# Scratch activations beside a grouped Silu, the Silu cut in two, and a PE step moved ahead at group borders

## The chip, the core and the metric

The kernel runs on one core of one Trainium2 chip. The metric is the device time of one execution in microseconds, the median of several runs. Engines: PE is TensorE (matrix products and transposes), DVE is VectorE, ACT is ScalarE, POOL is GpSimd, SP issues plain DMAs. Each engine executes its own instructions strictly in the order in which they are written, and semaphores order the engines against one another.

## The reference, cut to what matters

```python
xn = layernorm(x)                                # x: 8 sequences x 1024 tokens x 128
x = x + mamba2(xn, ...) + moe_ffn(xn, ...)

# mamba2, per sequence
zxbcdt = layernorm(xn) @ W_in.T                  # z 256, xBC 512, dt 4
conv = conv_b + sum(xp[:, k:k+l] * conv_w[:, k] for k in range(4))
xBC = conv * sigmoid(conv)                       # Silu of x (256), B (128), C (128)
...                                              # scan over chunks: states, Y_diag, Y_off
y = (Y + xs * D) * (z * sigmoid(z))              # Silu of the gate
y = y * rsqrt(mean(y * y) + eps) * rms_w
out = x + y @ W_out.T
```

The second branch is a mixture of 8 experts with the best 2 of each token. It is computed after the scan, and the change does not touch it.

## The kernel before, in words

After a preparation (normalisation, transposes, routing, decays) comes the scan. The 8 sequences of 1024 tokens are worked in chunks of 128 tokens, 64 chunks in all; a chunk is number `j` (0 to 7) of sequence `b`, and `nn = 8b + j`. Four chunks make a group of 512 tokens (16 groups), and `q = j % 4` is the place of a chunk in its group. Sequences 0 and 7 are written out; sequences 1 to 6 run in a hardware loop on every engine (`over_sequences`), so their semaphore waits compare against a value held in a register.

While the chunks of one group are scanned, the next group is projected into the other half of `act`:

- PE `project` (L705 to L714) makes six tiles of 128 channels x 512 tokens, two in each of the chunks q = 0, 1, 2. ACT `keep_proj` (L498) takes each out of bank 0, and `tap0` (L505) multiplies it with the last convolution tap.
- DVE `other_taps` (L990) adds the other three taps of the four convolution tiles, 12 instructions spread over q = 0, 1, 2 by the table FILL. The first stands in q = 0 behind `by_token` of the chunk's successor.
- ACT `silu` (L518), in q = 3, waits for all 12 taps and for the six projections, then applies Silu in place: one instruction for the four convolution tiles (128 x 2048), one for the two gate tiles (128 x 1024). The first raises `silu_done`. Exp (`decays`, L526) and Silu need different tables, and the program gets an ACT_TABLE_LOAD before the first use of each after the other.

Each chunk passes these steps. PE `exponents` makes the exponents of the decay matrix and ACT `decays` its exponential `l_sb`. PE `front` (L726 to L734) makes C times B and transposes X and B of the chunk; for the first chunk of a group it waits for `silu_done`. DVE `by_token` (L1070) makes `xdt`, `b_sb` and `m_sb` from it. PE `middle` (L736 to L749) makes the products of the chunk, after the y of the chunk before is out of the bank (`y_done`). DVE `outputs` (L1084) makes the state and `y_sb`. PE `turn_y` transposes y, DVE `skip` and `gate` finish it, ACT `square`, PE `project_out` and ACT `keep_out` form the output rows. ACT `row` and POOL write the normalised tokens out for the experts.

In chunk j, PE issues: exponents(j+1), front(j+1) if q < 3, project, project_out(j-3), middle(j), turn_y(j-1), project, and front(j+1) here if q = 3. DVE issues outputs(j-1), skip(j-2), a tap, gate(j-2), a tap, by_token(j+1) with a tap inside, and taps. ACT issues keep_out(j-4), decays(j+1), row(j), then what of halo, keep_proj, tap0 and silu belongs to the chunk, with square(j-2) among it; in q = 3 that is silu and then square.

"Group border" below is the stretch from the last tap of a group to the first tap of the next.

Of the kernel before, what the change touches and what calls it, by code (L numbers as in the profile page):

```python
# [24 lines left out]
ACT = mybir.ActivationFunctionType  # L25
AX = mybir.AxisListType.X

P = 128
# [10 lines left out]
GC = GT // P  # L39
NG = NB * SEQ // GT  # L40
SC = SEQ // P
NCT = CONV // P
# [17 lines left out]
def program(nc, x, ln_w, ln_b, w_in_t, w_dt, conv_w, conv_b, dt_bias, a_log, d_skip, rms_w, w_out_t,  # L60
            router, gate_w, up_w, down_w, out):
    ctx = ExitStack()
    with ctx:  # L63
        def sb(name, shape, dt=F32):
            return ctx.enter_context(nc.sbuf_tensor(name, shape, dt))

        def sem(name):
            return ctx.enter_context(nc.semaphore(name))
# [57 lines left out]
        state = sb("state", [P, DI])  # L126
        state_k = sb("state_k", [P, DI])
        small = sb("small", [P, 1432])
        x_hi = sb("x_hi", [P, 2, PS], F32R)
        x_lo = sb("x_lo", [P, 2, PS], F32R)  # L130
        rows = sb("rows", [P, R, K, ROW])
# [61 lines left out]
        proj_ps, proj_done, halo_done, tap0_done, taps_done, silu_done, gate_silu = (sem(n) for n in (  # L193
            "proj_ps", "proj_done", "halo_done", "tap0_done", "taps_done", "silu_done", "gate_silu"))
# [54 lines left out]
        def is_first(m):  # L249
            return isinstance(m, int) and m <= 0  # L250

        def is_last(b):
            return isinstance(b, int) and b == NB - 1

        def group_act(g):

            return act[:, (g % 2) * NAT * GT:(g % 2 + 1) * NAT * GT].rearrange("p (t n) -> p t n", n=GT)

        def in_group(j):
            return slice((j % GC) * P, (j % GC + 1) * P)  # L260
# [89 lines left out]
        def _(pool):  # L350
            n = [0]

            def chain(ins):

                n[0] += 1
                ins.then_inc(pool_chain, 1)
                pool.wait_ge(pool_chain, n[0])
# [4 lines left out]
            pool.tensor_copy(rows[:, 0, 0, D:D + 1], tokid[:, 0:1]).then_inc(consts, 1)  # L362
            for t, v in ((ident, 0.0), (upper, 1.0), (strict_b, 1.0), (mask_b, 0.0)):
                chain(pool.memset(t[:, :], v))
            pool.memset(ones[:, :], 1.0)
            chain(pool.memset(ones_b[:, :], 1.0))
            chain(pool.affine_select(out=ident[:, :], in_=ident[:, :], compare_op=ALU.not_equal, fill=1.0, base=0,
# [85 lines left out]
        def _(act_e):  # L453
            A = nc.scalar.activation
            n = [0]
# [60 lines left out]
                act_e.wait_ge(halo_done, g + 1)  # L516

            def silu(g, par):  # L518
                act_e.wait_ge(taps_done, (g + 1) * NCT * HALO)
                act_e.wait_ge(proj_done, (g + 1) * NAT)  # L520
                conv, gate = (act[:, (par * NAT + t) * GT:(par * NAT + t + n) * GT]
                              for t, n in ((0, NCT), (NCT, NAT - NCT)))
                A(conv, conv, ACT.Silu).then_inc(silu_done, 1)
                A(gate, gate, ACT.Silu).then_inc(gate_silu, 1)

            def decays(nn, u):  # L526

                act_e.wait_ge(dd_done, nn + 1)
                A(l_sb[:, u, :], bank[2][:, :], ACT.Exp).then_inc(l_done, 1)  # L529
# [10 lines left out]
            act_e.wait_ge(top2_done, 1)  # L540
            A(tv[4], tv[3], ACT.Exp).then_inc(top2_exp, 1)
            silu(0, 0)
            decays(0, 0)
            act_e.wait_ge(dp_done, 1)
# [102 lines left out]
        def _(pe):  # L647
# [57 lines left out]
            def project(b, half, g6, i):  # L705

                if not (isinstance(g6, int) and g6 + i < 1):
                    pe.wait_ge(proj_done, g6 + i)
                t = ORDER[i]
                c = slice(DI + t * P, DI + (t + 1) * P) if t < NCT else slice((t - NCT) * P, (t - NCT + 1) * P)  # L710
                for a, (w, v) in enumerate(((w_hi, xw_hi), (w_hi, xw_lo), (w_lo, xw_hi))):
                    m = mm(bank[0][:, :], w[:, c], v[:, bass.ds(b * SW + PADW + half * GT, GT)], start=(a == 0),  # L712
                           stop=(a == 2))
                m.then_inc(proj_ps, 1)  # L714

            def exponents(b, j):

                nn, pr, o = b * SC + j, (j // 2) % 2, j % 2
                pe.wait_ge(ld_dd[pr], 32 * (b * 2 + j // 4 + 1))
                if not (is_first(b) and j < 1):  # L720
                    pe.wait_ge(l_done, nn)
                mm(bank[2][:, :], dd_l[:, pr, o, :], dd_r[:, pr, o * NH * P:(o + 1) * NH * P], start=True, stop=False)
                mm(bank[2][:, :], ident_b[:, :], mask_b[:, :].unsqueeze(1).broadcast_to([P, NH, P]),  # L723
                   start=False, stop=True).then_inc(dd_done, 1)

            def front(b, j):  # L726

                if j % GC == 0:
                    pe.wait_ge(silu_done, b * 2 + j // GC + 1)
                ab, cs, fb = group_act(j // GC), in_group(j), bank[3 + j % 2]  # L730
                mm(fb[:, 0:P], ab[:, BT, cs], ab[:, CT, cs], start=True, stop=True)
                for i, t in enumerate((XT0, XT0 + 1, BT)):
                    tp = nc.tensor.transpose(fb[:, (i + 1) * P:(i + 2) * P], ab[:, t, cs], ident[:, :])  # L733
                tp.then_inc(front_done, 1)  # L734

            def middle(b, j):  # L736

                nn, u = b * SC + j, j % 2
                if is_first(b) and j < 1:
                    pe.wait_ge(m_done, 1)  # L740
                else:
                    pe.wait_ge(y_done, nn)
                pe.wait_ge(xde_done, nn + 1)
                for h in range(NH):
                    mm(bank[5][:, h * HD:(h + 1) * HD], m_sb[:, u, h * P:(h + 1) * P],  # L745
                       xdt[:, u, h * HD:(h + 1) * HD], start=True, stop=True)
                if j:
                    mm(bank[5][:, DI:2 * DI], group_act(j // GC)[:, CT, in_group(j)], state[:, :], start=True, stop=True)
                mm(bank[6][:, 0:DI], b_sb[:, u, :], xde[:, u, :], start=True, stop=True).then_inc(mid_done, 1)  # L749

            def turn_y(nn, u, early):
                pe.wait_ge(y_done, nn + 1)
                if not early:
                    pe.wait_ge(skip_done, nn)
                for c in range(2):
                    tp = nc.tensor.transpose(bank[1][:, c * P:(c + 1) * P], y_sb[:, u, c * P:(c + 1) * P], ident[:, :])
                tp.then_inc(yt_done, 1)

            def project_out(nn, u, early):
                pe.wait_ge(sq_done, nn + 1)  # L760
                if not early:
                    pe.wait_ge(o_kept, nn)
                for c in range(2):
                    mm(bank[7][:, 0:D], yg[:, u, c * P:(c + 1) * P], wo_sb[:, c, :], start=(c == 0), stop=(c == 1))  # L764
                for c in range(2):
                    m = mm(bank[7][:, D:D + 1], sq[:, u, c * P:(c + 1) * P], ones[:, 0:1], start=(c == 0),
                           stop=(c == 1))
                m.then_inc(o_done, 1)
# [9 lines left out]
            mm(bank[5][:, :], ones_b[:, :], ohf, start=True, stop=True).then_inc(rank_ps, 1)  # L778
            exponents(0, 0)
            front(0, 0)  # L780
            pe.wait_ge(slots_done, 1)

            def sequence(b):
                first, last = is_first(b), is_last(b)
                for j in range(SC):
                    nn, q, g = b * SC + j, j % GC, j // GC
                    ahead = not (last and j == SC - 1)
                    more = not (last and g == 1) and q < 3
                    nxt = (b if g == 0 else b + 1), 1 - g, (b * 2 + g + 1) * NAT
                    if ahead:  # L790
                        exponents(b, j + 1)
                    if ahead and q < 3:
                        front(b, j + 1)
                    if more:
                        project(*nxt, 2 * q)
                    if not (first and j < 3):
                        project_out(nn - 3, (j - 3) % 2, first and j < 4)
                    middle(b, j)
                    if not (first and j < 1):
                        turn_y(nn - 1, (j - 1) % 2, first and j < 2)  # L800
                    if more:
                        project(*nxt, 2 * q + 1)
                    if ahead and q == 3:
                        front(b, j + 1)

            over_sequences(pe, sequence)
            project_out(NT - 3, (NT - 3) % 2, False)
            turn_y(NT - 1, (NT - 1) % 2, False)
# [458 lines left out]
```

## Time and profile before

| | us |
|---|---|
| median of 3 runs (lowest to highest) | 803.54 (801.28 to 805.50) |
| the profiled execution, its device time | 798.37 |
| its span, first to last instruction | 795.9 |
| PE busy | 640.6 |
| DVE busy | 591.2 |
| ACT busy | 467.5 |
| POOL busy | 458.2 |

The rows that the prediction uses come from this one profiled execution. Preparation fills the first 95 us, the scan with its start and its tail runs until about 524 us, and the experts and the final sums take the rest. There are 15 group borders inside the scan, 12 of them in the hardware loop.

### The profile page before, as it was taken

To read this page: it belongs to the slowest core of one execution; us is meant where nothing else is said; L and a number is where in the kernel's file an instruction comes from. 1 tells how busy PE (TensorE), PEld (TensorE's weight loads), DVE (VectorE), ACT (ScalarE), POOL (GpSimd) and SP (SyncE) were. 2 spreads that over 40 slices of the span, in tenths; PEclk is the share of its full clock that TensorE was granted. 3 is DMA by queue.
4 is the path that set the end of the run, shared out by engine and by line. 5 is a ranking of instruction groups with operands and counts; after the bars stand their busy time and mean duration, and the time that the engine had idled before them with its cause. 6 is when DMAs were issued, how large, how long until landed. Compare 5 with 4: busy or idle time off the path is not lost. (4 is left out here: it accounts for less than half of the span.)

```text
span 795.9 us, 15617 instructions
## 1 busy us (share of the span) xinstructions
PE 640.6 (80%) x3781; PEld 530.7 (67%) x3783; DVE 591.2 (74%) x1486; ACT 467.5 (59%) x966; POOL 458.2 (58%) x615
## 2 busy tenths in 40 slices
PE   0694618898898998999998898879999999999500
PEld 0694306676777776777777676758888888888400
DVE  7787897888987889887898889846666666666223
ACT  0452435787677776777768776535666666666300
POOL 3000006677776777776777777815666666666653
PEclk9999999999999999998999999879999999999855
DMA  9980100000000000000000001513333333333099
GB/s 303 259 166 0 29 0 16 23 27 23 26 22 21 22 25 22 25 21 22 21 22 25 25 22 53 156 39 91 111 103 112 109 106 107 113 104 116 23 290 340
DMA packets 72134, 62.51 MB, mean 79 GB/s; under 512 B 9544, under 2 KB 65231, under 8 KB 72112
## 3 DMA queue, kind: packets, MB, share of 16 engines
q1 hardware_dynamic: 63408, 45.19, 21.5%
q0 software_dynamic: 8704, 17.06, 6.2%
q8 instruction: 9, 0.15, 0.1%
q14 instruction: 13, 0.11, 0.1%
HBM read 30.73 MB, written 32.54 MB: 79 GB/s over the span
## 5 line engine op out<-in xcount | busy, mean ns | idle before, releaser
L440 POOL DMA_INDIRECT moe_d<-raw,slot_st x144 | 141.4, 982 | 91.0 <-issue 88.3
L414 POOL DMA_INDIRECT slots_d<-rows,slot_st x128 | 144.8, 1132 | 64.5 <-POOL rows L409 32.0
L999 DVE SCALAR_TENSOR_TENSOR act<-raw,taps,act 128x512 f32<-128x512 f32 x192 | 157.4, 826 | 10.4 <-ACT act L509 9.1
L394 POOL TENSOR_TENSOR xde<-xdt,e_end 128x256 f32<-128x256 f32 x64 | 44.6, 696 | 131.2 <-DVE xdt L1075 129.7
L745 PE MATMUL bank<-xdt,m_sb 128*128 128x64 f32 x512 | 73.3, 288 | 34.6 <-DVE y_sb L1096 25.7
L623 ACT ACTIVATE l_sb<-bank 128x256 f32<-128x256 f32 x144 | 47.4, 381 | 80.2 <-PE bank L824 80.2
L745 PEld LDWEIGHTS bank<-xdt,m_sb 128*128 128x128 f32 x512 | 65.1, 199 | 39.1 <-DVE y_sb L1096 28.9
L1189 DVE CAST x_hi<-bank 128x256 fp32r<-128x256 f32 x72 | 30.6, 425 | 74.6 <-PE bank L831 66.8
L850 PE MATMUL bank<-act,raw 128*128 x576 | 76.2, 276 | 0.2 <-issue 0.2
L850 PEld LDWEIGHTS bank<-act,raw 128*128 128x128 f32 x576 | 70.0, 192 | 0.5 <-issue 0.5
L824 PE MATMUL bank<-xw_hi,x_hi 128*128 x144 | 63.7, 442 | 4.3 <-DVE x_lo L1191 4.3
L1203 DVE SCALAR_TENSOR_TENSOR m_sb<-l_sb,rows,bank 128x256 f32<-128x256 f32 x144 | 62.3, 474 | 1.3 <-ACT l_sb L623 1.3
L502 ACT ACTIVATE raw<-bank,proj_b 128x512 f32<-128x512 f32 x64 | 44.1, 688 | 31.9 <-PE bank L712 31.0
L568 ACT ACTIVATE sq<-yg 128x256 f32<-128x256 f32 x64 | 26.3, 410 | 58.8 <-DVE yg L1126 58.7
L1075 DVE TENSOR_TENSOR xdt<-bank,dts 128x256 f32<-128x256 f32 x64 | 26.6, 416 | 44.9 <-PE bank L733 44.9
L824 PE MATMUL bank<-xw_lo,x_hi 128*128 x144 | 57.4, 399 | 0.0
L824 PE MATMUL bank<-xw_hi,x_lo 128*128 x144 | 57.3, 398 | 0.0
L712 PE MATMUL bank<-xw_hi,w_hi 128*128 (+1 forms) x96 | 48.8, 508 | 5.5 <-ACT raw L502 3.2
L509 ACT ACTIVATE act<-raw,cols,taps 128x512 f32<-128x512 f32 x64 | 52.0, 812 | 1.7
L764 PEld LDWEIGHTS bank<-wo_sb,yg 128*128 128x128 f32 x256 | 35.5, 195 | 21.0 <-issue 18.4
L424 POOL TENSOR_TENSOR state_k<-state,e_tot 128x256 f32<-128x256 f32 x56 | 37.5, 670 | 20.4 <-DVE state L1094 11.0
L529 ACT ACTIVATE l_sb<-bank 128x512 f32<-128x512 f32 x64 | 38.3, 598 | 18.2 <-PE bank L723 17.8
(230 smaller groups left out, 1712.0 us busy)
## 6 DMA issues: line engine op xcount, KB each, us to landing
slots_d<-rows SPq DMA_DIRECT2D x8, 1188.0 KB, 14.8
rows<-slots_d SPq DMA_DIRECT2D x72, 132.0 KB
act<-moe_d SPq DMA_DIRECT2D x12, 512.0 KB, 7.3
x_sb<-in_x SPq DMA_DIRECT2D x8, 512.0 KB, 6.5
act<-in_x SPq DMA_DIRECT2D x64, 64.0 KB, 2.0
out<-x_sb SPq DMA_DIRECT2D x8, 512.0 KB, 7.2
moe_d<-raw,slot_st POOLq DMA_INDIRECT x144
slots_d<-rows,slot_st POOLq DMA_INDIRECT x128, 2.5
```

The costliest lines, as they stand in the source:

```text
L394: nc.gpsimd.tensor_tensor(by_head(xde[:, u, :]), by_head(xdt[:, u, :]), per_head(e_end, nn), ALU.mult).then_inc(xde_done, 1)
L414: nc.gpsimd.indirect_dma_start(out=slots_d, out_offset=bass.IndirectOffsetOnAxis(ap=slot_st[:, r, c:c + 1], axis=0), in_=rows[:, r, c, :], ...
L440: nc.gpsimd.indirect_dma_start(out=moe_d, out_offset=bass.IndirectOffsetOnAxis(ap=slot_st[:, r, c:c + 1], axis=0), in_=ym[r][:, c * D:(c + ...
L502: A(proj[:, t, HALO:] if t < NCT else group_act(par)[:, t, :], bank[0][:, :], ACT.Identity, bias=proj_b[:, t:t + 1]).then_inc(proj_done, 1)
L509: A(group_act(par)[:, t, :], proj[:, t, HALO:], ACT.Identity, bias=cb_c[:, t:t + 1], scale=taps[:, t, HALO:]).then_inc(tap0_done, 1)
L623: a = A(l_sb[:, r % 2, c * F:(c + 1) * F], bank[2 + 2 * (r % 2) + c][:, 0:F], ACT.Silu)
L712: m = mm(bank[0][:, :], w[:, c], v[:, bass.ds(b * SW + PADW + half * GT, GT)], start=(a == 0), stop=(a == 2))
L745: mm(bank[5][:, h * HD:(h + 1) * HD], m_sb[:, u, h * P:(h + 1) * P], xdt[:, u, h * HD:(h + 1) * HD], start=True, stop=True)
L824: gu = mm(bank[2 + 2 * (r % 2) + c][:, :], xs[:, r % 2, c * P:(c + 1) * P], w[:, bass.ds(ex * (2 * F), 2 * F)], start=(a == 0), stop=(a == 2))
L850: o = mm(bank[1 + 6 * (r % 2)][:, c * D:(c + 1) * D], ht[r % 2][:, (2 * c + f) * P:(2 * c + f + 1) * P], dn_sb[:, bass.ds(ex * (2 * D) + f ...
L999: V.scalar_tensor_tensor(out=group_act(par)[:, t, :], in0=proj[:, t, k:k + GT], scalar=taps[:, t, k:k + 1], in1=group_act(par)[:, t, :], o ...
L1203: h = V.scalar_tensor_tensor(out=m_sb[:, r % 2, c * F:(c + 1) * F], in0=l_sb[:, r % 2, c * F:(c + 1) * F], scalar=rows[:, r, c, D + 1:D + ...
```

## The change

Three edits, in the scan alone. (1) ACT `silu` begins with a Silu of one column of a scratch tile `warm`, ahead of its two waits, and ends with an Exp of one column. (2) The Silu of the convolution tiles is two instructions: tokens 0 to 127 of all four tiles first, then tokens 128 to 511; each raises `silu_done`, and `front` waits for the first at the group's first chunk and for the second at its second chunk. (3) In the last chunk of a group PE issues `front` of the next chunk ahead of `middle`, no longer at the end of the chunk.

```diff
+        warm = sb("warm", [P, 3])
...
+            pool.memset(warm[:, 0:1], 0.0)
...
             def silu(g, par):
+                A(warm[:, 2:3], warm[:, 0:1], ACT.Silu)
                 act_e.wait_ge(taps_done, (g + 1) * NCT * HALO)
                 act_e.wait_ge(proj_done, (g + 1) * NAT)
                 conv, gate = (act[:, (par * NAT + t) * GT:(par * NAT + t + n) * GT]
                               for t, n in ((0, NCT), (NCT, NAT - NCT)))
-                A(conv, conv, ACT.Silu).then_inc(silu_done, 1)
+                tiles = conv.rearrange("p (t n) -> p t n", t=NCT)
+                A(tiles[:, :, 0:P], tiles[:, :, 0:P], ACT.Silu).then_inc(silu_done, 1)
+                A(tiles[:, :, P:], tiles[:, :, P:], ACT.Silu).then_inc(silu_done, 1)
                 A(gate, gate, ACT.Silu).then_inc(gate_silu, 1)
+                A(warm[:, 1:2], warm[:, 0:1], ACT.Exp)
...
             def front(b, j):
-                if j % GC == 0:
-                    pe.wait_ge(silu_done, b * 2 + j // GC + 1)
+                if j % GC < 2:
+                    pe.wait_ge(silu_done, (b * 2 + j // GC) * 2 + j % GC + 1)
...
                     if not (first and j < 3):
                         project_out(nn - 3, (j - 3) % 2, first and j < 4)
+                    if ahead and q == 3:
+                        front(b, j + 1)
                     middle(b, j)
                     if not (first and j < 1):
                         turn_y(nn - 1, (j - 1) % 2, first and j < 2)
                     if more:
                         project(*nxt, 2 * q + 1)
-                    if ahead and q == 3:
-                        front(b, j + 1)
```

## Rows read from the trace of the kernel before

**Rows 1.** The page's first line.

```profile
span 795.9 us, 15617 instructions
```

**Rows 2.** Busy time by stretch: length, PE, PEld, DVE, ACT, POOL, PEclk, DMA, GB/s.

```profile
180.00:495.00 315.00, 285.01 (x1661) 224.61 (x1662) 270.94 (x599) 230.06 (x437) 233.10 (x345) 0.96 0.07 23
524.00:796.00 272.00, 218.68 (x1447) 192.54 (x1445) 151.09 (x436) 139.87 (x357) 157.76 (x151) 0.90 0.45 129
```

**Rows 3.** Timeline of DVE at one border, 316 to 326 us: start, length.

```profile
316.18 0.88 DVE L999 SCALAR_TENSOR_TENSOR act<-raw,taps,act 128x512 f32<-128x512 f32 x1
...
321.38 0.42 DVE L1075 TENSOR_TENSOR xdt<-bank,dts 128x256 f32<-128x256 f32 x1 [2.33 <-PE bank L733]
...
324.82 0.28 DVE L1077 COPY b_sb<-bank 128x128 f32<-128x128 f32 x1
325.93 1.12 DVE L999 SCALAR_TENSOR_TENSOR act<-raw,taps,act 128x512 f32<-128x512 f32 x1 [0.83 <-ACT act L509]
```

**Rows 4.** Timeline of ACT at the same border.

```profile
315.91 0.51 ACT L556 ACTIVATE rows<-x_sb,tok 128x128 f32 x1
317.16 1.28 ACT L523 ACT_TABLE_LOAD   x1 [0.74 <-DVE act L999]
318.45 1.91 ACT L523 ACTIVATE act<-act 128x2048 f32<-128x2048 f32 x1
320.27 1.04 ACT L524 ACTIVATE act<-act 128x1024 f32<-128x1024 f32 x1
...
321.68 0.16 ACT L564 ACTIVATE tok<-bank 128x1 f32 x1
321.86 1.28 ACT L529 ACT_TABLE_LOAD   x1
...
325.07 0.82 ACT L509 ACTIVATE act<-raw,cols,taps 128x512 f32<-128x512 f32 x1
```

**Rows 5.** Timeline of PE at the same border.

```profile
318.11 1.10 PE L745 MATMUL bank<-xdt,m_sb 128*128 128x64 f32 x8 [1.39 <-DVE y_sb L1096]
...
319.97 0.38 PE L756 MATMUL bank<-ident,y_sb 128*128 128x128 f32 x2
320.42 0.49 PE L731 MATMUL bank<-act 128*128 128x128 f32 x2
...
321.16 0.50 PE L722 MATMUL bank<-dd_r,dd_l 10*128 10x512 f32 x1
...
321.82 0.38 PE L731 MATMUL bank<-act 128*128 128x128 f32 x2
...
322.29 0.47 PE L712 MATMUL bank<-xw_hi,w_hi 128*128 x1
...
322.83 0.39 PE L712 MATMUL bank<-xw_hi,w_lo 128*128 x1
```

**Rows 6.** Waits of ACT, 185 to 490 us: total us, times, longest.

```profile
ACT L523 <- DVE act L999: 3.0, 4, 0.7
```

**Rows 7.** Waits of DVE, 185 to 490 us: total us, times, longest.

```profile
DVE xdt L1075 <- PE bank L733: 36.9, 12, 4.5
DVE act L999 <- ACT act L509: 5.4, 9, 0.8
```

**Rows 8.** Busy time in the 8 us of three borders, columns as in Rows 2.

```profile
140.00:148.00 8.00, 6.87 (x36) 5.55 (x37) 4.95 (x17) 7.47 (x12) 4.94 (x8) 0.79 0.09 27
...
342.00:350.00 8.00, 7.33 (x40) 6.06 (x41) 4.72 (x14) 7.67 (x12) 5.24 (x11) 0.79 0.08 27
...
468.00:476.00 8.00, 6.60 (x33) 5.37 (x33) 4.30 (x13) 7.04 (x11) 5.34 (x9) 0.79 0.08 27
```

**Rows 9.** Timeline of ACT at the next border.

```profile
341.09 0.51 ACT L556 ACTIVATE rows<-x_sb,tok 128x128 f32 x1
341.72 1.28 ACT L523 ACT_TABLE_LOAD   x1
...
349.06 0.69 ACT L502 ACTIVATE raw<-bank,proj_b 128x512 f32<-128x512 f32 x1 [0.16 <-PE bank L712]
```

## Prediction

> **What bounds the kernel now.** I read first where time can change at all. The experts and sums behind 524 us are 272 us of the 796 and contain nothing that is edited [rows 1, 2]. In the scan no engine is saturated: of the 315 us between 180 and 495, PE is busy 285 and DVE 271 [rows 2]. So order and waits decide, and I followed one whole group in the timelines of DVE, ACT and PE.
>
> DVE works without a gap from the first tap of a group to its last and to the gate behind it. It stands still only at the border, twice: until the transposes of `front` arrive (2.33 us here, 36.9 us over twelve borders) and then, one chunk's work later, 0.83 us until ACT's `tap0` arrives (5.4 us in nine waits in all) [rows 3, 7]. The reader should see that the second wait, though the shorter, is what counts. The order of DVE is fixed: whatever reaches it earlier at the first wait makes it idle longer at the second. What leads to `tap0` is a chain on ACT without a hole: table load 317.16, convolution Silu, gate Silu, square and output copy, table load 321.86, exponential, row, halo, copy, `tap0` until 325.89 [rows 4]. It is 8.73 us long from the first load, and DVE's first tap starts 0.04 later, at 325.93, though DVE was free at 325.10 [rows 3]. So a full-clock border is ACT-bound by 0.8 us, and the group's period is this chain plus DVE's fixed work.
>
> **The scratch Silu.** In the loop the load waits for the last tap: tap end 317.06, load 317.16 [rows 3, 4]. The scratch instruction stands ahead of the waits, so the load starts when ACT is free, at 316.42 at this border [rows 4]; call that time F. The head start is 0.72. At the next border ACT is free at 341.60 and the load starts at 341.72 [rows 9]: 0.10. The view of waits says how often each is found: four waits for the tap, 3.0 us together, among twelve loop borders [rows 6]; the other eight have only the 0.10. Gain on ACT: 4 x 0.72 + 8 x 0.10 = 3.7 us.
>
> The Trainium skill ("ScalarE: Activation LUTs", What ACT_TABLE_LOAD costs) gives 2.66 us for every switch, 1.28 for the load and 1.38 for a drain. The load agrees with the 1.28 of [rows 4]; the drain does not show, since the Silu starts 0.01 us behind the load and the load of 321.86 starts 0.02 behind the copy ahead of it. By the page, twelve hidden switches would bring up to 32 us; by the rows, the head start caps them at 3.7.
>
> **The scratch Exp.** It moves the second load ahead of square and output copy. ACT has no idle time between them, so the chain is not shortened: gain 0. Square and output copy come 1.3 us later. PE's `project_out` of the next chunk needs them; they end at F+6.2 (321.84 is L+4.68 with L = 317.16; plus 1.29, 0.02 and 0.2), while PE has finished its projection only at F+6.8 (below). Covered with 0.6 us to spare. A scratch instruction itself costs between 0 and 0.16 (the 128x1 copy lasts 0.16, and most of it overlaps its neighbour) [rows 4]. Neighbours overlap by some 0.1, so I take 0.06 each, 0.12 for two.
>
> **Silu in two parts.** 2048 elements take 1.91 and 1024 take 1.04 [rows 4], so 0.85 ns each and 0.17 fixed. 512 elements take 0.61 and 1536 take 1.48; less an overlap of 0.09 (318.45+1.91-320.27) that is 0.09 more than before. With the scratch pair the chain is 0.2 longer (bounds 0.1 and 0.4). Twelve borders: +2.4. Net of the ACT terms: 2.4 - 3.7 = **-1.3 us** (bounds -2.5 and +1.1).
>
> **The front ahead of the products.** The first Silu part is ready at F+0.02+1.29+0.06+0.61, about F+1.98, and `front` starts at F+2.04. Before, `middle` started at L+0.95 and `front` at L+3.26 [rows 5]. So DVE gets its transposes 1.2 us (no head start) to 1.9 us earlier, while `middle` comes later: it now stands behind a wait for ACT. Behind it are queued its own products, `turn_y`, the exponents, the next front and the next projection. A front costs PE 0.47 when nothing waits (321.82 to 322.29), and `middle` 1.86 until `turn_y` (318.11 to 319.97) [rows 5]. State and y for DVE are ready at about F+4.6; DVE then needs 2.6 us until its `b_sb` ends, F+7.2, still 1.7 ahead of `tap0` at F+8.95. DVE's gain is thus eaten by its second wait. PE's work from `middle` to the end of the projection was 5.11 (318.11 to 323.22), of which 0.3 was the wait of `front`: 4.8. After the change it ends at F+6.84. ACT wants it at F+7.4 (324.35, its copy's start in that timeline, is 0.72 ahead of `tap0`). Slack 0.57: at full clock this edit costs nothing.
>
> At half clock the slack is gone. Seven of the 15 borders show a granted clock below 1, the first and last of them at 0.79 over 8 us [rows 8], which is 3.4 us at 1.2 instead of 2.4 GHz, and costs PE up to 1.7. One such border is that at 342: ACT's copy already waits 0.16 for PE [rows 9]. Its `middle` would start 1.0 later (343.64 against 342.67), less the 0.3 that `front` no longer waits: 0.7 late, against the 0.1 counted above, so 0.6 more. With a head start PE is as late as ACT was early, again 0.6 more than counted. Six loop borders are at half clock: **+3.6 us** (bounds 0, if PE's stretch falls elsewhere, and 6 x 1.1).
>
> **Borders outside the loop.** In sequences 0 and 7 the load is not held by the wait, so there is no head start. At the first one DVE has other work and its tap does not wait for ACT: its transposes come 1.2 us earlier, **-1.2** (bounds 0 and -2.8). At the second **+0.2**. Behind the last no taps follow, so DVE keeps its gain: outputs start at F+4.6 and not at about L+5.35, **-0.7** (bounds 0 and -2). The memset of one column on POOL lies in the preparation, beside DVE's and DMA's work: 0. SP's queue and all DMAs are unchanged; POOL's `xde` comes earlier behind `xdt` and nobody waits for it then.
>
> **Sum.** -1.3 + 3.6 - 1.2 + 0.2 - 0.7 = +0.6 us. The profiled execution took 798.4 (span 795.9), 5 below the median of the runs shown, 803.5, so 799.0 by its own measure and 804.1 as a median. Gains and costs of some microseconds cancel; the size that is large, DVE's 36.9, is not for sale.
>
> **Rivals.** *More borders at half clock (slower).* PE idled 1.39 us ahead of `middle` here [rows 5]. In the new order it idles until F+2.04, 1.7 to 1.8 us everywhere, because it has to wait for the Silu with nothing else allowed past. Each full-clock border that falls to 1.2 GHz delays the projection by about 1.5 us, 0.9 beyond the slack. With 0.6 on the account, four more of the eight full-clock borders pass 0.5%; all eight give +7.8, 811 us. For it: seven borders already have it. Against it: this border had 1.39 us of idle and kept its clock. The Trainium skill ("TensorE: Matmul & The Clock Gate", What's actually happening) says that activity releases the throttle and that the half rate is the default; the granted clocks here are of just these two levels, and by that rule a longer idle stretch can only add half-clock borders.
>
> *The transposes are what the group pays for (faster).* If the ACT chain is not the bound, each border gives the 0.7 to 1.4 us by which DVE's outputs start earlier: some 0.8 x 12 + 2 = 11.6, 792 us. For it: DVE's largest idle time by far is this one [rows 7], and at half-clock borders DVE does not wait for `tap0`. Against it: the second wait right behind. It decides from about 0.4 us per border on, so also in a weaker form, when the unbroken PE work after the front keeps the clock up.
>
> *The head start is no gain at all.* If the loop's waits cost as much between the scratch and the real Silu as they did ahead of the load, the sum is +0.6 + 0.8, 805, no different.
>
> **How the numbers follow.** Some 0.5% (4 us) is what a measurement of this kernel can tell from no change. My forecast, ACT sets the border and terms cancel: 0.50, 801 to 808. More half clock: 0.27, 806 to 812, two thirds of it beyond 807.5. The transposes pay: 0.23, 788 to 801, nearly all below 799.5. So faster 0.23, same 0.51, slower 0.26. The range 793 to 811 leaves out the far ends of both rivals.
>
> **What the profile would show.** Right: `xdt` waits some 1 us less at each loop border, and the wait of the first tap for `tap0` grows to about 1.7 us; a load starts at once behind ACT's row in the loop; the group period stays at 24.6 to 26 us. PE shows a wait of about 1.8 us ahead of `front`. Wrong if the period of full-clock borders falls by over 0.4 us, if the DVE wait for `tap0` stays near 0.8, or if more than ten of 15 borders show a clock below 1.

## The result and the profile after

The changed kernel takes 827.67 us (median of 10 runs, 821.84 to 830.84) against 801.44 us (10 runs of the kernel before, 795.82 to 805.50): a ratio of 1.0327 with a 95% interval of 1.0288 to 1.0366. It is 26 us slower. The prediction was 804.1 us, range 793 to 811, and no case in it reached this far.

First the stretch that lies in the scan in both kernels, in the view of busy time by stretch (columns as in [rows 2]), for the kernel after:

```profile
180.00:495.00 315.00, 281.78 (x1546) 222.60 (x1546) 248.79 (x556) 219.79 (x444) 212.86 (x321) 0.90 0.07 21
524.00:824.00 300.00, 241.89 (x1587) 211.90 (x1585) 171.87 (x485) 154.18 (x393) 177.69 (x181) 0.90 0.44 129
```

In the same 315 us PE issues 1546 matmuls where it issued 1661, in almost the same busy time, because its mean granted clock is 0.90 and no longer 0.96 [rows 2]. All other engines get less done too. The second row now begins inside the scan, since the scan ends some 26 us later.

Then one border at a time. There are 15 stretches of 8 us that begin at the Silu's table load (to the microsecond). Five of them in the kernel after:

```profile
140.00:148.00 8.00, 6.09 (x29) 5.29 (x30) 7.12 (x22) 7.04 (x12) 5.46 (x9) 0.79 0.09 27
...
220.00:228.00 8.00, 6.21 (x33) 4.88 (x33) 5.45 (x16) 7.35 (x13) 5.46 (x10) 0.79 0.08 25
246.00:254.00 8.00, 6.21 (x23) 4.91 (x22) 4.00 (x13) 6.35 (x11) 4.87 (x8) 0.63 0.08 25
...
356.00:364.00 8.00, 6.21 (x26) 5.16 (x25) 4.00 (x12) 6.60 (x11) 5.12 (x8) 0.58 0.08 25
...
520.00:528.00 8.00, 6.11 (x31) 4.74 (x32) 6.05 (x17) 7.17 (x12) 6.66 (x12) 0.79 0.69 220
```

All 15 are below full clock, from 0.57 to 0.79; before it was seven, three of them in [rows 8]. At 0.79 PE runs at half rate for 3.4 of the 8 us, at 0.58 for 6.7.

PE's timeline at the border of 330 us. `front` is L737 here, `middle` L751 to L755, `turn_y` L762, `exponents` L728, the projection L718:

```profile
330.18 0.51 PE L772 MATMUL bank<-ones,sq 128*128 128x1 f32 x4
332.47 0.49 PE L737 MATMUL bank<-act 128*128 128x128 f32 x2 [1.79 <-ACT act L527]
332.80 0.49 PE L739 MATMUL bank<-ident,act 128*128 128x128 f32 x3
333.12 1.56 PE L751 MATMUL bank<-xdt,m_sb 128*128 128x64 f32 x8
334.48 1.17 PE L754 MATMUL bank<-state,act 128*128 128x256 f32 x2
335.44 1.06 PE L755 MATMUL bank<-xde,b_sb 128*128 128x256 f32 x2
336.29 0.64 PE L762 MATMUL bank<-ident,y_sb 128*128 128x128 f32 x2
336.86 0.50 PE L728 MATMUL bank<-dd_r,dd_l 10*128 10x512 f32 x1
...
338.53 0.39 PE L718 MATMUL bank<-xw_hi,w_lo 128*128 x1
```

PE stands still for 1.79 us (2.32 at the first border, 1.78 or 1.79 at the 14 others), and then everything behind the front runs long: the products take 1.56 where they took 1.10 [rows 5], and from the start of the products to `turn_y` it is 3.17 us in place of 1.86. The load here began at 330.40, so the projection ends 8.5 us behind it, not 6.1.

DVE at the same border (`xdt` L1081, the state's and y's first step L1097, the tap L1005):

```profile
333.43 0.42 DVE L1081 TENSOR_TENSOR xdt<-bank,dts 128x256 f32<-128x256 f32 x1 [1.07 <-PE bank L739]
...
336.73 0.42 DVE L1097 TENSOR_TENSOR yo_sb<-bank,e_cs 128x256 f32<-128x256 f32 x1 [2.08 <-PE bank L755]
...
340.53 0.95 DVE L1005 SCALAR_TENSOR_TENSOR act<-raw,taps,act 128x512 f32<-128x512 f32 x1 [1.21 <-ACT act L511]
```

One wait of 2.33 us [rows 3] has become 1.07 us for the front and 2.08 us for the products; the first tap comes 10.1 us behind the load and not 8.8. The waits of DVE from 185 to 490 us (total, times, longest), to set beside [rows 7]:

```profile
DVE act L1005 <- ACT act L511: 23.2, 20, 2.1
DVE yo_sb L1097 <- PE bank L755: 21.7, 11, 2.3
DVE xdt L1081 <- PE bank L739: 18.1, 18, 1.7
```

The wait for the front is halved, 36.9 to 18.1, as the edit wants. The other two together went from 5.4 (there was none for the products before) to 44.9. ACT did what was written: the load starts 0.02 us behind ACT's row (329.87 and 0.51 long), and ACT then waits for PE, ahead of the exponential:

```profile
330.40 1.28 ACT L521 ACT_TABLE_LOAD   x1
331.70 0.20 ACT L521 ACTIVATE warm<-warm 128x1 f32<-128x1 f32 x1
331.81 0.61 ACT L527 ACTIVATE act<-act 128x512 f32<-128x512 f32 x1
332.32 1.47 ACT L528 ACTIVATE act<-act 128x1536 f32<-128x1536 f32 x1
...
337.71 0.60 ACT L535 ACTIVATE l_sb<-bank 128x512 f32<-128x512 f32 x1 [0.93 <-PE bank L729]
```

### The profile page after: what moved, and what is told of

The parts are those of the page before. It is cut to its first block and busy times, and to the rows that moved or that the text cites. A ratio compares the mean times of both kernels' runs of the same rounds, so it can differ in the third digit from the quotient of the medians.

```text
span 823.0 us, 15690 instructions
## 1 busy us (share of the span) xinstructions
PE 662.4 (80%) x3781; PEld 548.2 (67%) x3783; DVE 589.4 (72%) x1486; ACT 473.8 (58%) x1014; POOL 454.8 (55%) x616
## 5 line engine op out<-in xcount | busy, mean ns | idle before, releaser
L416 POOL DMA_INDIRECT slots_d<-rows,slot_st x128 | 146.7, 1146 | 64.6 <-POOL rows L411 41.0
L1005 DVE SCALAR_TENSOR_TENSOR act<-raw,taps,act 128x512 f32<-128x512 f32 x192 | 155.6, 812 | 33.4 <-ACT act L511 31.6
L751 PE MATMUL bank<-xdt,m_sb 128*128 128x64 f32 x512 | 77.3, 300 | 13.6 <-DVE y_sb L1102 8.4
L751 PEld LDWEIGHTS bank<-xdt,m_sb 128*128 128x128 f32 x512 | 71.1, 214 | 17.2 <-DVE y_sb L1102 11.0
L426 POOL TENSOR_TENSOR state_k<-state,e_tot 128x256 f32<-128x256 f32 x56 | 35.3, 630 | 48.1 <-DVE state L1100 31.1
L737 PE MATMUL bank<-act 128*128 128x128 f32 x128 | 31.0, 330 | 29.9 <-ACT act L527 29.9
L718 PE MATMUL bank<-xw_hi,w_hi 128*128 (+1 forms) x96 | 49.7, 518 | 5.6 <-ACT raw L504 3.2
L770 PEld LDWEIGHTS bank<-wo_sb,yg 128*128 128x128 f32 x256 | 37.2, 202 | 21.6 <-issue 18.5
```

Of the source, the lines that this page charges most:

```text
L416: nc.gpsimd.indirect_dma_start(out=slots_d, out_offset=bass.IndirectOffsetOnAxis(ap=slot_st[:, r, c:c + 1], axis=0), in_=rows[:, r, c, :], ...
L1005: V.scalar_tensor_tensor(out=group_act(par)[:, t, :], in0=proj[:, t, k:k + GT], scalar=taps[:, t, k:k + 1], in1=group_act(par)[:, t, :], o ...
```

## The experiments

Two theories were to be told apart. By the *clock theory* the loss comes from PE's clock, which falls at every border because PE has nothing to do until the first part of the Silu is done. By the *order theory* it comes from the place of the products behind that Silu, at any clock. The tool for it is a filling of products that nobody uses, issued while PE would otherwise wait:

```python
def keep_clock(n):
    for _ in range(n):
        mm(bank[3][:, 0:256], ident_b[:, :], mask_b[:, :].unsqueeze(1).broadcast_to([P, 2, P]),
           start=True, stop=True)
```

They write into the bank that the moved front overwrites. Each is 0.12 us at full clock. The results, with the borders (of 15) that show half clock within the 8 us behind the load, and the mean distance of one border to the next over 12 groups:

| kernel | us, median | ratio (95% interval) | half-clock borders | mean period, us |
|---|---|---|---|---|
| before | 799.4 to 801.4 | 1 | 7 | 25.2 |
| after | 827.7 | 1.0327 (1.0288 to 1.0366) | 15 | 27.3 |
| after, 14 filling | 789.9 | 0.9852 (0.9792 to 0.9912) | 0 | 24.7 |
| after, 7 filling | 793.6 | 0.9931 (0.9898 to 0.9965) | 2 | 24.9 |
| after, 14 filling in the second chunk | 826.7 | 1.0337 (1.0276 to 1.0399) | 13 | 26.8 |
| after, front at its old place | 800.7 | 0.998 (0.9944 to 1.0016) | 11 | 25.4 |
| the same, 6 filling | 794.5 | 0.9933 (0.9904 to 0.9961) | 0 | 24.8 |
| after without scratch pair | 824.7 | 1.0323 (1.0261 to 1.0384) | 12 | 26.8 |
| the same, 14 filling | 787.9 | 0.9864 (0.9808 to 0.992) | 0 | 24.6 |
| before, front moved | 852.7 | 1.0635 (1.0567 to 1.0703) | 15 | 28.0 |
| the same, 24 filling | 809.2 | 1.0128 (1.0074 to 1.0182) | 0 | 25.8 |
| before, 6 filling | 797.2 | 0.9961 (0.992 to 1.0001) | 0 | 24.9 |

The kernels were measured in four sets, each against the kernel before in the same set, whose medians are those of the first line. Differences between kernels of two sets, of some microseconds, are therefore less certain than the ratios. Borders and periods are of one profiled execution of each kernel.

### The wait filled

```diff
                     if ahead and q == 3:
+                        keep_clock(14)
                         front(b, j + 1)
```

> The changed kernel, with 14 products of 256 columns (bf16, the mask through the identity, into bank 3 that the front overwrites) ahead of the front in the last chunk of each group. They compute nothing that is used. They fill about 1.5 of the 1.8 us in which PE waits for the Silu. Clock theory (the loss is that PE's clock falls at every border because of that idle time): half-clock borders fall from 15 to a few, the projection ends about 6.9 us after the table load in place of 8.4 to 11.0, the first tap starts at about 8.95 and the time is within 0.5% of the kernel before, 798 to 806 us. Order theory (the loss is that the products stand behind the Silu, at any clock): the time stays at 820 to 830 us.

Measured: 789.92 us, 38 us below the changed kernel, with all its edits in place and the same instructions plus 14 per group. The stretch of the scan, and PE at one border (the load is at 312.64; L778 is the filling):

```profile
180.00:495.00 315.00, 296.74 (x1879) 235.59 (x1877) 272.06 (x608) 239.70 (x486) 235.92 (x353) 1.00 0.09 29
```

```profile
312.79 1.69 PE L778 MATMUL bank<-mask_b,ident_b 128*128 128x256 bf16 x14
314.72 0.49 PE L737 MATMUL bank<-act 128*128 128x128 f32 x2 [0.24 <-ACT act L527]
315.04 0.49 PE L739 MATMUL bank<-ident,act 128*128 128x128 f32 x3
315.37 1.00 PE L751 MATMUL bank<-xdt,m_sb 128*128 128x64 f32 x8
...
317.44 0.50 PE L728 MATMUL bank<-dd_r,dd_l 10*128 10x512 f32 x1
```

The front starts at the same 2.07 us behind the load as in the kernel after. Only the clock is different, 1.00, and from the products to the exponents it is 2.07 us where it was 3.74. The order theory falls: the order is the same here. Neither theory allowed for a result 1.5% below the kernel before; the expectation had stopped at 798 us.

DVE's waits from 185 to 490 us in this kernel:

```profile
DVE act L1011 <- ACT act L511: 18.5, 12, 1.7
DVE xdt L1087 <- PE bank L739: 13.3, 13, 1.1
DVE yo_sb L1103 <- PE bank L755: 7.6, 12, 0.9
```

This is the picture that the prediction drew: the wait for the front falls to 13.3/13, 1.0 us a border, and the wait of the first tap for `tap0` grows to 18.5/12, 1.5 us.

### Half of it filled

The same edit with `keep_clock(7)`.

> The changed kernel with 7 unused products of 256 columns ahead of the moved front in place of 14, so about 0.9 of the 1.8 us idle time remains, near the 0.75 to 1.4 us that the kernel before has there. If the clock answers to how much of the time PE works, half-clock borders lie between the 15 of no filling and the 0 of 14 products, like the 7 of the kernel before: 5 to 12, and 795 to 812 us. If any filling, whatever its size, sets it right: 0 to 2 borders and 788 to 792 us.

Measured: 793.61 us and 2 half-clock borders. PE still idles 0.99 us ahead of the front, more than the 0.75 to 0.8 at several borders of the kernel before, and yet the clock holds at 13 borders of 15. My guess of 5 to 12 was wrong. The other reading, that any filling is enough, allowed 0 to 2 borders, which fits, and 788 to 792 us, which is missed by 1.6. One of the two lost borders is the first, where PE still idles 1.53 us. At the other, the border of 314, the half rate lasts 6.8 us, and the next border comes 27.05 us later and not 24.6: this one costs 2.4 us.

### The same work at another place

```diff
                     if ahead and q < 3:
+                        if q == 1:
+                            keep_clock(14)
                         front(b, j + 1)
```

> The changed kernel with the same 14 unused products, but ahead of the front in the second chunk of each group, away from the wait for the Silu, so the same extra work at another place. If the clock is lost by the idle time at the border: still half clock at 12 to 15 borders, 820 to 832 us. If any extra PE work in the group would hold the clock: 790 to 800 us.

Measured: 826.71 us, like the changed kernel, with the idle time ahead of the border's front unchanged at 1.79 us. More work for PE in the group does not help; it has to stand where PE waits.

### The move alone, unfilled and filled

The kernel before with only the third edit, so that the front waits for the whole Silu, 3.25 us behind the load; and the same with `keep_clock(24)`.

> The kernel before with the front moved ahead of the products and nothing else, so PE waits for the whole Silu, until 3.2 us after the load and not 2.0. Clock theory: idle time of about 3 us ahead of each front, half clock at all 15 borders, products 1.2 us later than in the changed kernel: 835 to 850 us. Order theory: about the same figure, as the products are 1.2 us later still at 15 borders, 840 to 850. The run tells how much the other two edits repair.

> The front moved alone, with 24 unused products ahead of it, about 2.6 of the 3.1 us that PE waits there for the whole Silu. Clock theory: full clock at nearly all borders; front 3.25 us after the load, projection end near 8.1, first tap near 9.7, 0.9 us later than in the filled kernel before, so 797 + 13 = 806 to 812 us, and the other 40 of the 853 us without filling are the clock's. Order theory: 840 us or more.

Measured: 852.74 and 809.24 us. The first is above what either theory had given (835 to 850), the second inside the 806 to 812 of the clock theory. Here the two costs separate. Per border in the filled kernel:

```profile
320.77 2.78 PE L772 MATMUL bank<-mask_b,ident_b 128*128 128x256 bf16 x24
323.99 0.49 PE L731 MATMUL bank<-act 128*128 128x128 f32 x2 [0.43 <-ACT act L523]
...
324.64 1.00 PE L745 MATMUL bank<-xdt,m_sb 128*128 128x64 f32 x8
...
328.38 0.40 PE L712 MATMUL bank<-xw_hi,w_lo 128*128 x1
```

The load was at 320.73, so the projection ends 8.05 behind it, past ACT's need at 7.2, and the first tap comes at 9.65: order costs 809.2 - 797.2 = 12 us over the filled kernel before. The clock costs 852.7 - 809.2 = 43.5 us. The split Silu is what removes the order's cost, since it brings the front forward by 1.2 us: with it, and without the scratch pair, the filled kernel below takes 787.9 us.

### The front left at its old place, unfilled and filled

```diff
+                    if ahead and q == 3:
+                        keep_clock(6)
                     middle(b, j)
...
                     if more:
                         project(*nxt, 2 * q + 1)
+                    if ahead and q == 3:
+                        front(b, j + 1)
```

The first pair of added lines is in the filled kernel only; both leave out the moved front.

> The changed kernel with the front at its old place, so scratch activations and the split Silu alone. Both theories: the front no longer waits, since the first part is ready 2.0 us after the load and the products start at 0.95; the ACT chain is 0.2 us longer and starts 0.1 to 0.7 us earlier. 798 to 804 us against 801 to 804 of the kernel before; half-clock borders 4 to 9 of 15.

> Scratch activations and split Silu with the front at its old place, and 6 unused products ahead of the products of the last chunk. Clock full at nearly all borders. If at full clock the border is set by ACT's chain alone, as predicted, where the front stands does not matter: first tap 9.0 us after the load, period 24.6, 788 to 792 us, the same as the filled changed kernel. If the moved front is what gains at full clock: 794 to 798 us, like the filled kernel before.

Measured: 800.66 us, no different from before, and 794.45 us filled. The move is therefore the edit that loses: with it 827.7, without it 800.7. At full clock it gains, 794.5 - 789.9 = 4.5 us. Of this the periods in the loop give 12 x (24.76 - 24.65) = 1.3. The first border gives 2.5: from it to the next it is 27.63 us with the front at its old place and 25.11 with the move. There DVE works out the expert indices behind `m_sb`, and less than half of the 2.5 is the move itself, as the kernel before with filling shows (its table load is at 140.01; columns as in [rows 2], then DVE's fourth tap behind the border):

```profile
149.00:153.00 4.00, 4.00 (x16) 3.44 (x17) 3.93 (x9) 0.42 (x1) 3.15 (x6) 0.57 0.06 19
```

```profile
155.09 0.75 DVE L1006 SCALAR_TENSOR_TENSOR act<-raw,taps,act 128x512 f32<-128x512 f32 x1 [1.52 <-ACT act L509]
```

With the move the first tap comes 9.3 us behind the load, without it 10.2 (10.4 in the kernel before with filling). The rest is clock again. With the front at its old place PE waits once more at this border, 1.15 us for `y_sb` (2.03 in the kernel before with filling), then runs at half rate for 3.4 us, and DVE waits 1.5 us for ACT. With the move that wait of PE is 0.15 us and the clock stays full. So "0 half-clock borders" in the table counts the 8 us behind the load alone.

A second result does not fit the simple story: without the move and unfilled PE idles only 0.76 us at each loop border, and still 11 of 15 borders are at half clock, where 4 to 9 had been expected. That is four more than in the kernel before with its 0.75 to 1.4 us.

### The scratch pair left out, unfilled and filled

> The changed kernel without the scratch pair and without filling. PE's wait ahead of the front stays about 1.8 us, so half clock at nearly all borders stays: 820 to 830 us, with the chain 0.2 us shorter at 14 borders at most 3 us less than the changed kernel. If the scratch activations had a share in the loss: 805 to 815.

> The filled changed kernel (14 unused products) without the two scratch activations. The load stands behind the wait for the taps again. If the fill's 790 us come from the early load, the load starts 0.1 to 0.7 us after ACT is free at every loop border, the group period goes from 24.6 to 24.7 to 25.1 and the time to 791 to 797 us. If the scratch pair only lengthens the chain, the period falls by 0.1 and the time to 788 to 790.

Measured: 824.71 and 787.88 us, 3 and 2 us below their partners with the pair, which were measured in other sets. By the ratios (1.0323 against 1.0327, 0.9864 against 0.9852) nothing can be told apart, and the second measurement of the filled one, below, is at 790.3. The traces are clearer: in the filled kernels the chain from load to the end of `tap0` is 9.00 with the pair and 8.82 without, and without it the load starts 0.10 us behind the last tap at every loop border, where ACT has been free for 0.12. The pair costs 0.18 and wins 0.10.

### The kernel before, filled

```diff
+                    if ahead and q == 3:
+                        keep_clock(6)
                     middle(b, j)
```

> The kernel before with 6 products of 256 columns (about 0.65 us at full clock, nothing of it used) ahead of the products of the last chunk of each group, where PE idles 0.75 to 1.4 us. Clock theory: the 7 half-clock borders of the kernel before go down to 0 to 3 and the time falls by 2 to 6 us. Order theory: the clock at the borders costs nothing there, the time stays within 1 us.

Measured: 797.15 us, ratio 0.9961 (0.992 to 1.0001): a gain of 3 us at the edge of what can be told, with the 7 half-clock borders gone and five such stretches left elsewhere in the groups.

### The best version again

> The best version so far, the split Silu and the moved front with 14 unused products ahead of it and no scratch activations, measured in more rounds: 786 to 790 us, 1.2 to 1.7% below the kernel before.

Measured: 790.31 us, ratio 0.9876 (0.9831 to 0.992), at the upper end of the 786 to 790 expected. Split Silu, moved front and 14 filling products, without scratch activations, are 1.2 to 1.4% below the kernel before in the two measurements, and 4.5 to 4.8% below the changed kernel.

## Why the prediction was wrong, point by point

**ACT's chain sets the border at full clock: right.** In the filled changed kernel, which is the changed kernel at full clock, the steps behind the load stand where the prediction put them: front 2.07 (predicted 2.04, counted from when ACT is free), exponents 4.79, end of the projection 6.86 (6.84), end of `tap0` 9.00 (8.95), first tap 9.04. The filled kernel with the front at its old place starts the front at 3.12, and its first tap stands at 9.04 all the same. The first wait of DVE shrinks, the second grows, and the period is 24.6 us at most borders. The rival that the transposes are what the group pays was wrong inside the loop.

**The failing step is the clock.** The prediction took the six half-clock loop borders of the kernel before as given, each with one stretch of 3.4 us, and charged 0.6 us each: "Six loop borders are at half clock: +3.6 us (bounds 0 ... and 6 x 1.1)". The changed kernel has twelve of twelve, with stretches of 3.4 to 10.2 us. The slower clock costs 27.3 - 24.7 = 2.6 us per period, 31 us over twelve periods, of the 38 us between 827.7 and 789.9. The two borders ahead of the loop add 4 us (26.44 and 27.39 us to the next load against 25.11 and 24.62). In the two profiled executions, which are 35.9 us apart, that is nearly all. As a check, the granted clock of 0.90 over 315 us is 63 us at half rate, 31 us of PE work lost there.

**The rival had the mechanism and the wrong price.** More half-clock borders had a chance of 0.27, and its description holds: 1.79 us of idle time at a border, predicted as 1.7 to 1.8. The Trainium skill ("TensorE: Matmul & The Clock Gate", What's actually happening) says that activity releases the throttle, and filling the idle time with activity took the count from 15 of 15 to 0. What I drew from that, that a longer idle stretch can only add half-clock borders, holds for the long ones (7 to 15) and fails among the short ones: 11 borders with 0.76 us, 2 with 0.99. I priced one border at 0.9 us and all at 7.8, because I let the half rate last 3.4 us. Eight of the fifteen borders have more than that. Then PE reaches ACT late and ACT reaches DVE late; at 10.2 us the first tap comes 12.6 us behind the load.

**The trace of before had both signs.** The argument against the rival was one border, that of 317, which had 1.39 us of idle time and kept its clock. The kernel before has four such loop borders, and the other three were at half clock:

```profile
267.00:275.00 8.00, 6.61 (x32) 5.58 (x33) 4.30 (x13) 7.16 (x11) 5.34 (x9) 0.79 0.08 26
...
367.00:375.00 8.00, 6.80 (x25) 5.48 (x25) 3.48 (x11) 6.18 (x8) 4.52 (x9) 0.57 0.08 25
```

```profile
268.39 1.45 PE L745 MATMUL bank<-xdt,m_sb 128*128 128x64 f32 x8 [1.39 <-DVE y_sb L1096]
...
368.20 1.97 PE L745 MATMUL bank<-xdt,m_sb 128*128 128x64 f32 x8 [1.39 <-DVE y_sb L1096]
...
469.44 1.15 PE L745 MATMUL bank<-xdt,m_sb 128*128 128x64 f32 x8 [1.40 <-DVE y_sb L1096]
```

Of the eight with 0.75 to 0.89 us, three were. At the border of 367 the half rate lasted 6.8 us and the first tap came 10.4 us behind the load, not 8.8: the price of a long stretch could be read there, 1.7 us. By these rows both the chance of 0.27 and the price of 0.9 were low. The stated chance of a slower result, 0.26, is also more than its source gives: two thirds of 0.27 are 0.18.

**The scratch Silu's 3.7 us: not there in these kernels.** It rested on four borders where the load waited 0.7 us for the last tap (of the other eight, seven had the 0.10 and the one at 242.70 nothing). In the versions with split Silu and moved front those borders are gone without the pair too; 0.12 us remains at each, of which 0.10 can be won, 1.2 us in all, less 2.2 for the longer chain. What the scratch Exp does alone was not tested. With the front at its old place the pair and the split together are worth 12 x (24.89 - 24.76) = 1.6 us at full clock, close to the -1.3 of the prediction's ACT terms; there the pair was not tested by itself.

**Split Silu: right**, 0.61 and 1.47 us measured against 0.61 and 1.48.

**First border -1.2: right for the part that was meant.** The transposes and all of DVE's steps behind them come 0.9 to 1.2 us earlier. The whole gain at full clock is 2.5 to 2.7 us (25.11 against 27.63 and 27.81), near the bound of 2.8, but for another reason: without the move a second wait of PE at this border loses the clock. In the changed kernel half clock eats most of it (26.44 against 27.07 before).

**The sum at full clock.** Left alone by the clock, the edits would have been worth 797.2 - 789.9 = 7 us of gain, where the prediction's terms without its clock term give 3.0. The first border is 1.5 us of the difference, by the clock as just said. The second border, put at +0.2, comes out at +0.1 (24.62 against 24.50), and the -0.7 behind the last one was not told apart. The periods in the loop, 24.65 against 24.89, give 2.9 over twelve, where the prediction had 1.3: the move itself gains 1.3 there and had been put at nothing.

**Open.** Why the kernel without the move is at half clock at 11 borders with 0.76 us idle, and the half-filled kernel only at 2 with 0.99, is not settled: the idle time just ahead of the border is not all that decides. Nor is it settled what makes a stretch last 3.4, 6.8 or 10.2 us. It is not that PE is left without work again. At the border of 356 of the changed kernel the clock is halved from 357.3 to 367.5, and PE works without a pause behind the front (all of the 8.00 us here, columns as in [rows 2]):

```profile
359.00:367.00 8.00, 8.00 (x28) 6.41 (x27) 3.87 (x11) 4.71 (x10) 3.78 (x7) 0.50 0.06 19
```

One pattern does show in the four kernels that have the moved front and nothing in the wait (the changed one, the one with 14 in the second chunk, the one without scratch pair, and the kernel before with the move). All 31 border stretches of 3.4 us begin after the front has started. Of the 24 longer ones, 19 begin while PE still waits for the Silu, and 5 do not. So the length goes with the point at which the half rate begins, but no run here varied that alone.

## What to carry to other kernels

Moving work of an engine ahead of work that was ready is a trade even when the ready work has slack: look at what the queue does while the moved item waits. On PE the wait can have a second price, the clock, and that price is not bounded by the usual half-clock stretch seen before the change. Look at every border of the trace, not at one. Test it with a filling of unused products at the very place of the wait; it cost nothing here, since the front started at the same 2.07 us behind the load with 14 of them and without. If the filling gains, put real work there, or keep it.

## What was not expected of the hardware

The spread of the kernel before from run to run follows the granted clock for the most part. In one set of 19 runs the shortest, 794.11 us, had a mean clock of 0.950 and the longest, 805.76 us, one of 0.933. The filled changed kernel had 788.82 to 792.66 us at 0.962 to 0.956. An edit of PE's order can thus also be read by the spread that it leaves.

What a lost clock costs can be seen inside one execution too: the half-filled kernel, with the same instructions at each border, had a period of 24.6 us where the clock held and 27.05 where it did not.

A full clock at the table load does not mean a full clock in the group: the kernel before with 6 filling products kept it at all 15 borders and still had five half-rate stretches of 3.4 us between them, the first right behind a wait of 2.03 us for DVE.
